# A later start for GpSimd's early weight splits at the end of the second attention

### What is the reference?

```python
x = _layernorm(x + _L1_attn_ref(x, ...))      # 16 heads, ALiBi, causal
x = _layernorm(x + _L1_ffn_ref(x, ...))       # the feed-forward below

def _L1_ffn_ref(x, w12, w3, router_w, expert_bias, sw1, sw2, sw3):
    g = x @ sw1.T
    u = x @ sw2.T
    shared_out = jax.nn.silu(g) * u @ sw3.T
    scores = jax.nn.sigmoid(x @ router_w.T)
    ...                                       # top 2 of 8 experts
    return shared_out + routed_out
```

### What was edited?

GpSimd waits, ahead of chunk 10 (the third early chunk), until all eight row tiles of the second attention's end are normalised. Everything that follows in its program comes behind that wait.

```diff
             for c in EARLY:
+                if c == EARLY[2]:
+                    pool.wait_ge(ln_done, LN_B * b + 3 * NT)
                 ffn_split(b, c)
             pool.wait_ge(rw_in, 16 * b + 16)
             pool.wait_ge(rw_hi, b + 1)
```

### What did one profiled run look like?

The page is one execution under the profiler, slowest core; times in us unless marked ns, Lnnn a source line. Parts: engine busy times, 40 slices in busy tenths (PEclk is TensorE's granted clock), DMA queues, the critical chain, the costliest instruction groups (busy, mean ns, idle before and its releaser), DMA issues.

```text
span 1624.9 us, 30890 instructions
## 1 busy us (share of the span) xinstructions
PE 1531.4 (94%) x10614; PEld 1325.6 (82%) x10614; DVE 1102.2 (68%) x2705; ACT 931.1 (57%) x2054; POOL 696.0 (43%) x756
## 2 busy tenths in 40 slices
PE   8999999999999999899998999999999999998996
PEld 7888889889888667678988898898988886666885
DVE  6767667677746788474677676676767368874756
ACT  5666565655544577643666665656655346775453
POOL 1635434554552122443545455444654612225642
PEclk9999999999999999999999999999999999999998
DMA  3110000020120332124220100000201113313243
GB/s 134 46 53 17 27 1 16 26 72 22 40 68 5 73 63 53 30 103 137 102 95 9 70 18 27 16 4 22 92 1 52 58 31 65 62 34 104 72 137 111
DMA packets 48195, 88.02 MB, mean 54 GB/s; under 512 B 9600, under 2 KB 30480, under 8 KB 46928
## 3 DMA queue, kind: packets, MB, share of 16 engines
q1 hardware_dynamic: 43552, 75.28, 16.1%
q0 software_dynamic: 3744, 10.26, 1.8%
q10 hardware_dynamic: 768, 0.79, 0.2%
HBM read 60.18 MB, written 19.76 MB: 49 GB/s over the span
## 4 chain that ended last, share of the span: by engine, by line
PE 63%; DVE 15%; ACT 10%; issue 7%; POOL 4%; DMA 1%; ACTq 0%; DVEq 0%; POOLq 0%; SPq 0%
PE ps L409 16%; PE ps L411 15%; PE ps L410 14%; PE ps L1214 4%; PE ps L1196 4%; PE ps L1161 3%; ACT E L1411 3%; DVE nmax L1810 3%; PE ps L924 2%; ACT PT L1572 2%; POOL E L2279 2%; DVE On L1728 2%; ACT PT_h L1393 1%; DVE PT_l L1785 1%; POOL xs L2410 1%
## 5 line engine op out<-in xcount | busy, mean ns | idle before, releaser
L1411 ACT ACTIVATE E<-ps,nmax 128x128 f32<-128x128 f32 (+7 forms) x256 | 189.1, 742 | 208.2 <-DVE nmax L1810 207.8
L2276 POOL TENSOR_SCALAR E<-E,mixc 128x128 f32<-128x128 f32 (+7 forms) x128 | 97.1, 759 | 394.5 <-DVE mixc L1778 394.5
L1810 DVE TENSOR_REDUCE nmax<-ps 128x1 f32<-128x128 f32 (+7 forms) x256 | 183.4, 750 | 12.8 <-PE ps L901 12.6
L2279 POOL TENSOR_TENSOR E<-E 128x128 f32<-128x128 f32 (+7 forms) x128 | 182.4, 1425 | 10.7
L1572 ACT ACTIVATE PT<-ps 128x512 f32<-128x512 f32 x288 | 154.0, 602 | 57.3 <-PE ps L1196 56.5
L409 PE MATMUL ps<-V_h,PT_h 128*128 128x256 f32 x576 | 166.7, 289 | 1.7 <-DVE O L1790 1.7
L410 PE MATMUL ps<-V_l,PT_h 128*128 128x256 f32 x576 | 162.6, 282 | 0.0
L411 PE MATMUL ps<-V_h,PT_l 128*128 128x256 f32 x576 | 162.5, 282 | 0.0
L409 PE MATMUL ps<-K_h,Q_h 128*128 128x512 f32 (+3 forms) x384 | 147.1, 383 | 8.9 <-ACT E L1411 5.6
L2337 POOL TENSOR_SCALAR_AFFINE_SELECT PT<-PT 128x256 f32<-128x256 f32 (+1 forms) x160 | 57.0, 361 | 201.9 <-ACT PT L1572 200.6
L1785 DVE TENSOR_TENSOR PT_l<-ps,PT_h 128x128 fp32r<-128x128 f32 (+7 forms) x128 | 96.8, 756 | 61.3 <-ACT PT_h L1393 60.6
(11 more groups left out here) (265 smaller groups left out, 4608.8 us busy)
## 6 DMA issues: line engine op xcount, KB each, us to landing
Wa_raw<-in_wa SPq DMA_DIRECT2D x8, 1024.0 KB, 6.1
Fw_raw<-in_fa SPq DMA_DIRECT2D x32, 256.0 KB, 2.7
E_raw<-in_fe SPq DMA_DIRECT2D x8, 768.0 KB, 7.2
xs<-in_xs SPq DMA_DIRECT2D x2, 2967.0 KB, 12.2
Wo_raw<-in_wo SPq DMA_DIRECT2D x8, 512.0 KB, 3.6
yg<-ys SPq DMA_DIRECT2D x8, 512.0 KB, 5.2
xg<-xs SPq DMA_DIRECT2D x6, 645.0 KB, 8.3
KS<-QK_h SPq DMA_DIRECT2D x56, 64.0 KB
```

What stands on the lines that cost most here:

```text
L1411: nc.scalar.activation(e[:, 0:w], ps[m][:, 0:w], ACT.Exp, bias=nmax[:, s % 4, m:m + 1], accum_out=lsum[:, s % 4, m:m + 1]).then_inc(exp_do ...
L1810: nc.vector.tensor_reduce(nmax[:, s % 4, m:m + 1], ps[m][:, 0:(q_tile(s, last) + 1) * P], AX.X, ALU.max, negate=True).then_inc(nmax_ready[ ...
L2279: nc.gpsimd.tensor_tensor(e1, e1, e2, ALU.add).then_inc(p_ready, 1)
```

### How long did it take before?

| what | us |
|---|---|
| time, median of 3 runs | 1629.93 (1626.77 to 1630.62) |
| the profiled execution: its own time / its span | 1626.66 / 1624.9 |
| TensorE (PE) busy | 1531.4 (94%) |
| VectorE (DVE) busy | 1102.2 (68%) |
| ScalarE (ACT) busy | 931.1 (57%) |
| GpSimd (POOL) busy | 696.0 (43%) |
| PE in the chain that ended last | 63% of the span |
| DVE in that chain | 15% of the span |
| one early chunk on GpSimd, cast and subtraction | 0.82 and 1.85 |

### What was predicted before the run?

TensorE was taken as the bound, fed by VectorE's residual and normalisation chain. Router waits less the normalisation gain, 2 x 5.3 - 2.2 = +8.4 us on 1629.9, gave 1638 us, range 1630.5 to 1644.

### Faster or slower?

Run time went up by 1.1%.

| kernel | us, median | ratio to before (95% interval) |
|---|---|---|
| before | 1628.04 (8 runs) | 1 |
| with the change | 1646.77 (7 runs) | 1.0111 (1.0098 to 1.0123) |

What follows compares the result with a forecast made beforehand.

Steps and rivals of the forecast that it cites:

- the chain of waits: Second attention's end to router: held split delays fifth chunk's load, then experts' loads 5.6 us, ScalarE's cast, transposed rows, TensorE.
- The main term, TensorE's wait at the router: At the router product: TensorE waits about 6.2 - 0.9 = 5.3 us in each batch, counted as 2 x 5.3.
- That the normalisation would gain 2.2 us: VectorE's first four row normalisations take about 1.4 us with GpSimd held back: 1.9 us off first batch, 0.3 us second.
- That the experts' loads would be issued at 701.2 us,: Load queue, first batch: experts' loads go out behind the fifth chunk and constants, at about 701.2 instead of 695.6 us.
- That their data would be there at 705.7 to 706.9 us, and TensorE wait 5.3 us,: ScalarE's cast of the experts' first pair: ready about 699.5, data about 705.7 to 706.9; TensorE waits 5.3 us per batch.
- That the third to fifth chunks would be split before their steps came, and the routing move along unharmed,: Behind the wait: chunks are split before their steps; the routing chain moves by as much as TensorE's 5.3 us wait.
- The strongest way to the other side,: Experts' first pair lands early enough, or steps behind the router absorb the delay; 2.2 us gain stays: 1627.5 us.

Runs made afterwards that it cites:

- run 18: Not a label of a run: the words are "run 18 times", of the unchanged kernel before, which lay between 1625.4 us and 1635.1 us.

### Why was the prediction wrong?

The prediction was 1638 us, 8.4 us more than before, between 1630.5 and 1644; measured were 1646.77 against 1628.04 us, a ratio of 1.0111. The direction and the chain of waits were right. The main term, TensorE's wait at the router, was 10.6 us for both batches and measured 14.5; the slower products behind that wait, 3.1 us, were left out; and 3.5 us came outside the part of the kernel that the prediction looked at.

**The main cause.** GpSimd's wait stands ahead of the third early weight chunk. That chunk's split frees the raw buffer of the fifth chunk, whose load stands in the in-order load queue ahead of the experts' weights. So the experts' data came late, ScalarE, which takes its instructions in order, stood 8.36 us at their cast, and TensorE stood 7.50 us in the first and 6.98 us in the second batch for transposed rows whose high part ScalarE had not yet made. Two measurements bear it out. With the experts' loads alone held back by 5.2 us, and GpSimd left as it was, TensorE waited 3.71 and 3.76 us at the same place and the kernel took 1639.83 us beside 1627.12 for the kernel before (ratio 1.0076). With GpSimd's wait one chunk later, so that the fifth chunk's load wasn't held, it took 1630.09 us (1.0017).

**That the normalisation would gain 2.2 us** (1.9 and 0.3) held. The first four took 1.38 and 1.39 us instead of 3.28 and 1.71, and the next SiLU came 2.4 and 0.3 us sooner, counted from the attention's last copy of values. The extra 0.5 us of the first batch goes with the clock: TensorE's wait for the rows shrank from 1.95 to 0.47 us, its granted clock stayed at 1.00 where it had been 0.52, and its nine fillers took 2.3 instead of 3.3 us. The Trainium skill, page "SBUF — State Buffer", section "Who interferes with whom", says that VectorE and GpSimd share a pair of ports, and that where a VectorE instruction uses it, the one that comes second blocks until the other's instruction is done. This trace agrees: four operations of 1.39 us beside an idle GpSimd took 3.28 us beside its subtractions of 1.85 us.

**That the experts' loads would be issued at 701.2 us,** 5.6 us later, came out at 701.19, in part by luck: 0.5 us of it had come before the attention's end, and from there the loads were 5.0 us later than before. The second batch, which was taken to be like the first, had them 7.4 us later.

**That their data would be there at 705.7 to 706.9 us, and TensorE wait 5.3 us,** is the step that failed. The sum took the earlier of the two times, 4.5 us after the issue. The data was used 6.75 us after the issue in the first batch (at 707.94 us) and 6.26 us in the second, and the wait was 7.50 and 6.98 us: short by 2.2 and 1.7 us, which is what the load took beyond 4.5. With the later of its two times the prediction would have had a wait of 6.5 us. Held alone, with no chunk ahead, the same load was there after 5.16 and 5.20 us. With 384 KB of another chunk issued just ahead, it took 5.50 to 7.15 us, six times in three kernels. So it goes slower behind the chunk as a rule; the spread of these six wasn't explained.

**A term was left out: the clock behind the wait.** While TensorE stood still its granted clock fell from 1.00 to 0.50, 2.4 to 1.2 GHz, and the router's twelve products took 4.2 and 4.5 us instead of 2.8. With 30 filler products in the wait the clock stayed at 1.00, the two batches' stretches from the attention's last copy of values to the first scatter of rows to the experts were 1.9 and 1.4 us shorter, and the kernel took 1642.40 us (1.0091). The Trainium skill, page "TensorE: Matmul & The Clock Gate", part 1, section "What's actually happening", says that the clock is set by how busy the engine has been recently, 1.2 GHz when idle and 2.4 GHz when busy; both stretches agree.

Summed up from the trace, over the same stretches: in the first batch -2.4 + 7.5 + 1.4 = +6.5 us (the stretch grew by 6.65), in the second -0.3 + 7.0 + 1.7 = +8.4 us (it grew by 8.6). Of the other 3.5 us, 0.5 us had come before the first stretch, and 1.5 us came behind it in each batch, in parts that the change doesn't touch. There a gap of TensorE of the same length was followed by another clock, in the second batch one of 2.40 us before (clock 1.00 behind it) and 2.39 us after (0.61). The next two fences show the one of the first batch, by stage, before and after, around a gap that ends at 864.08 us in the one (2.12 us long) and at 871.28 us in the other (2.11 us):

```profile
862.00:865.00 3.00, 0.92 (x9) 0.95 (x10) 1.40 (x3) 2.75 (x8) 2.72 (x3) 1.00 0.00 0
865.00:868.00 3.00, 3.00 (x28) 3.00 (x27) 1.77 (x3) 1.19 (x2) 1.29 (x2) 1.00 0.00 0
```

```profile
869.00:872.00 3.00, 0.89 (x9) 0.78 (x9) 1.44 (x4) 2.87 (x8) 2.73 (x3) 0.99 0.00 0
872.00:875.00 3.00, 3.00 (x17) 3.00 (x16) 1.31 (x2) 1.01 (x1) 1.47 (x2) 0.50 0.00 0
```

That these 3 us follow from the change, and not from the one execution, wasn't shown; the kernel before, profiled once, had no such drop there, and all six kernels of the experiments had one within 850 to 900 us. The kernel before itself, run 18 times beside four of them, lay between 1625.4 us at a mean granted clock of 0.995 and 1635.1 us at 0.990, so that differences of this size come without any change.

**That the third to fifth chunks would be split before their steps came, and the routing move along unharmed,** held for the change. But it holds because everything slid together: GpSimd's lateness is a second, smaller delay hidden behind the first. With the change kept and ScalarE's casts of the experts one step later, TensorE didn't wait for the rows any more, but 1.71 us in each batch for the router's weights, which GpSimd splits; the ratio to the kernel before was 1.0074, as the later casts made a new wait at the ranking product. Two kernels that loaded the fifth chunk behind the experts freed ScalarE and won as little. TensorE waited 4.98 us for the router's weights in the one (1.0087). In the other, with those weights split ahead of the wait, it waited 6.13 us at the ranking product, beside operations of VectorE that took up to 1.84 us next to GpSimd's subtractions for the experts (1.0071). In both, the chunk loaded last came 6 us or more after its issue and held GpSimd for over 3 us more. So the 4.98 us are more than the change alone hides, and how much of the 6.13 us is the change's was not measured. Neither shift was worth making.

**The strongest way to the other side,** that the steps behind the router would take the delay up, found nothing to stand on: no part of the delay was taken up before the scatter. (Its 1627.5 us is 1627.7 by the prediction's own 2.2 us.)

### What carries over to other kernels?

Ask of a wait put into one engine's program which buffer the held instruction frees, and which load waits for that buffer: behind it stands the whole in-order queue, and behind the late data every in-order engine that uses it. Time a load by one that has the same bytes issued ahead of it, and add to a wait of TensorE what the next products cost at half clock. And where one engine's work is pushed back, count every later deadline of that work: removing the delay that shows may bring out another beneath it, and a load moved back to remove it may make a third.

### What did the runs show of the hardware?

A small operation of VectorE can cost as much as the whole GpSimd instruction beside it: the same 128x64 operation took 0.19 us in the kernel before and 1.84 us in two other kernels, beside subtractions of about 1.85 us. Which ones are hit depends on how the two engines' work lies together. In the kernel before, and with the change, two operations of the routing took 1.3 and 1.5 us and the rest about 0.2 us each. In the kernel with the fifth chunk loaded last and the router's weights split first, more of them were hit, and TensorE waited 6.13 us.

A gap of TensorE of 2.1 us was followed by a granted clock of 1.00 in one kernel and of 0.50 in the other, with the same instructions around it. The length of a gap alone did not tell what it cost.
